# DLRM tower on one core: tables rounded by ScalarE straight from their rows, a fifth pair of table buffers, other orders of loads and of work

## The chip, the cores and the metric

The kernel runs on one NeuronCore of one Trainium2 chip. The metric is the device time of one execution in microseconds (us); the times given are medians of several executions. Five engines work in parallel, each through its own queue in order, and wait for each other through semaphores: TensorE (PE in the rows; PEld are its weight loads), VectorE (DVE), ScalarE (ACT), GpSimd (POOL) and SyncE (SP), which here only issues DMAs.

## What is computed

512 samples each have 26 ids, one into each of 26 embedding tables (rows of 128 floats, 1000 to 125000 rows), and one dense vector of 128. All 351 dot products between the 27 vectors of a sample, followed by the dense vector, go through three dense layers:

```python
e = jnp.stack([tbl_0[ids[:, 0]], ..., tbl_25[ids[:, 25]]], axis=1)
combined = jnp.concatenate([sparse_x, dense_x[:, None, :]], axis=1)
interact = jnp.einsum('bfd,bgd->bfg', combined, combined)
z = interact[:, _TRIU_I, _TRIU_J]
h = jnp.concatenate([z, r_dense_x], axis=1)
h = jnp.maximum(h @ W_top1 + b_top1, 0.0)
h = jnp.maximum(h @ W_top2 + b_top2, 0.0)
y = h @ W_top3
```

## The kernel before

The batch is four tiles of 128 samples, t = 0 to 3. A feature's vectors reach the transposed tile `xt` in one of two ways.

**Looked up.** Eleven small tables are loaded whole and multiplied by one-hot matrices on TensorE. They form seven units (`UNITS`, u = 0 to 6). Units 0 to 3 hold two tables each, for all four tiles; unit 4 holds one table for all tiles; units 5 and 6 hold one each, for tiles 1 to 3. A table is cut into 8 (units 5 and 6: 10) chunks of 128 rows. For each chunk a one-hot matrix of the unit's ids is made, on VectorE (`hot_dve`, a ring of 6 buffers) or, for the chunks listed in `BY_ACT`, on ScalarE in two steps (`distance`, then `hot_act`). To keep the precision of fp32, a table is split into an upper part `table_hi` and a rest `table_lo`, both fp32r, and each chunk is two matmuls, L354 and L356. The split takes three steps before the change: VectorE masks the raw rows into `upper` (`mask_table`, L589), ScalarE copies `upper` into `table_hi` (`copy_upper`, L740), and VectorE subtracts `upper` from the raw rows in two halves (`rest_of_table`, L601). Raw rows live in a ring of three buffers in `raws`, `table_hi` and `table_lo` in a ring of four (`TABLE_RING`); a buffer of it comes free when TensorE is through with the unit that used it. The first half of table 0 is used raw, in fp32 (L346).

**Gathered.** The other features of each tile come by indirect DMAs that GpSimd issues one after another (L309), 62 in all: 17 for tile 0 and 15 for each of tiles 1 to 3, number 0 to 61 in this text. One gather brings 128 rows of one table into `x`; TensorE transposes them in groups of one to four (`turn_groups`, L373, `bank_t`), and ScalarE or VectorE copies a group to `xt`. A group's transposes wait for the landing of their own gathers. Tile 3's last three groups hold gathers 55 to 57, 58 to 60 and 61.

For each tile, `grams` (L393) forms the dot products, 64 matmuls, and the result is copied to `raws` and turned through DRAM (`turn_grams` on SyncE) into `zt`, the operand of `layer_1_pairs` (L436). The last tile is turned on TensorE instead (`fold`, `turn_pairs`). `layer_1_dense` (L426), `layer_2` (L450) and `layer_3` (L459) follow; `move_h1` and `move_h2` add the bias and clip.

The order is written out by hand for every engine. TensorE's, before:

```python
grams(0); look_up(5, ...); turn_groups(1, range(2, GROUPS[1])); look_up(6, ...)
turn_groups(2, range(0, 2)); grams(1); layer_1(0, True)
turn_groups(2, range(2, GROUPS[2])); layer_2(0, 0); grams(2); layer_2(0, 1); layer_1(1, True)
...
turn_groups(3, range(3, 4)); layer_2(2, 0); turn_groups(3, range(4, GROUPS[3])); layer_2(2, 1); grams(3)
```

Ahead of that it works through the units 0 to 4, with one group of tile 0 between one unit and the next (two during unit 1). SyncE's queue of loads starts with the ids, tables 0 to 3 and unit 1's ids, then the dense input and the ids of all other units, then tables 4 and 5, the weights around table 6, and tables 7 to 10. A table's load waits until the raw buffer three tables earlier has been subtracted from.

## Time and profile before

| | us |
|---|---|
| median of 3 executions | 108.17 (107.87 to 108.22) |
| the profiled execution | 107.8 |
| its span, first to last instruction | 106.0 |

| engine | busy us in the span | share |
|---|---|---|
| TensorE | 97.9 | 92% |
| VectorE | 68.6 | 65% |
| ScalarE | 59.2 | 56% |
| GpSimd | 65.1 | 61% |

Times in rows count from the start of the span. The busy times of TensorE overlap each other at their ends, so that the distance between two starts says more than a duration. GpSimd's share leaves out the short issue step between two gathers, though the engine does nothing else then.

### The profile page before, as it was taken

How to read it: one execution, taken by the hardware profiler on the slowest of the kernel's cores; microseconds unless marked ns; L12 is line 12 of the kernel's file. 1: busy time of each engine (PE TensorE's matmuls, PEld its weight loads, DVE VectorE, ACT ScalarE, POOL GpSimd, SP SyncE). 2: the span in 40 equal slices, each digit the busy share in tenths (PEclk: the TensorE clock that was granted, in tenths of full speed). 3: DMA queues.
4: the chain of work that ended last, by engine and by line, in shares of the span. 5: the costliest groups of instructions: out<-in, count | busy, mean ns of one | idle time of the engine just before them, and what ended most of it. 6: DMA issues, size and time to landing. Idle time of an engine off the chain costs nothing.

```text
span 106.0 us, 2510 instructions
## 1 busy us (share of the span) xinstructions
PE 97.9 (92%) x995; PEld 84.6 (80%) x995; DVE 68.6 (65%) x133; ACT 59.2 (56%) x91; POOL 65.1 (61%) x69
## 2 busy tenths in 40 slices
PE   5999996789979999999996999999899999999892
PEld 5975884468848888889995989999799899958890
DVE  4999999998899699998536626523810323196211
ACT  4467769749999998599644046241704113272021
POOL 2777777877787877787777777777777730000000
DMA  2999999999476511012173412444164210000000
GB/s 48 345 336 386 371 351 381 399 341 367 144 262 170 211 53 48 29 49 56 49 202 94 100 49 56 176 123 119 50 223 109 65 49 0 6 0 0 6 0 1
DMA packets 8537, 15.44 MB, mean 146 GB/s; under 512 B 3821, under 2 KB 4717, under 8 KB 8526
## 3 DMA queue, kind: packets, MB, share of 16 engines
q1 hardware_dynamic: 6398, 10.96, 30.1%
q0 software_dynamic: 1984, 4.07, 13.7%
q10 hardware_dynamic: 144, 0.26, 1.1%
q8 instruction: 8, 0.13, 0.5%
q14 instruction: 3, 0.02, 0.1%
HBM read 13.95 MB, written 1.33 MB: 144 GB/s over the span
## 4 chain that ended last, share of the span: by engine, by line
PE 69%; DVE 19%; issue 5%; DMA 3%; ACT 1%; DVEq 0%
PE bank_a L393 15%; PE bank_m L436 10%; DVE hot_dve L580 9%; PE bank_a L354 7%; PE bank_a L356 7%; PE bank_m L450 6%; PE bank_m L354 5%; PE bank_t L373 5%; PE bank_m L356 5%; DVE table_lo L601 5%; DVE upper L589 4%; PE bank_m L426 4%; DMA id_rows<-in_onehot_ids 3%; PE bank_t L459 2%; PE bank_a L402 1%
## 5 line engine op out<-in xcount | busy, mean ns | idle before, releaser
L309 POOL DMA_INDIRECT x<-in_table,ids_sb x62 | 64.4, 1039 | 20.0 <-issue 18.0
L580 DVE TENSOR_SCALAR hot_dve<-id_rows,row_id 128x1024 fp32r<-128x1024 int16 (+2 forms) x50 | 27.3, 594 | 0.7 <-PE bank_m L356 0.5
L354 PE MATMUL bank_a<-hot_dve,table_hi 128*128 128x512 f32 x46 | 19.1, 416 | 2.7 <-DVE hot_dve L580 2.6
L356 PE MATMUL bank_a<-hot_dve,table_lo 128*128 128x512 f32 x46 | 18.0, 392 | 0.0
L393 PE MATMUL bank_a<-xt 128*64 128x54 f32 x512 | 15.8, 223 | 0.2 <-issue 0.2
L393 PEld LDWEIGHTS bank_a<-xt 128*64 128x64 f32 x512 | 15.3, 138 | 0.8 <-issue 0.6
L601 DVE TENSOR_TENSOR table_lo<-raws,upper 128x512 fp32r<-128x512 f32 (+1 forms) x20 | 13.9, 714 | 2.0 <-PE bank_a L356 1.8
L570 DVE COPY raws<-bank_a 32x216 f32<-32x216 f32 (+2 forms) x20 | 9.3, 464 | 7.5 <-PE bank_a L393 5.5
L354 PEld LDWEIGHTS bank_a<-hot_dve,table_hi 128*128 128x128 f32 x46 | 8.6, 188 | 6.4 <-DVE hot_dve L580 4.4
L740 ACT CAST table_hi<-upper 128x1024 fp32r<-128x1024 f32 (+2 forms) x11 | 11.4, 1053 | 3.3 <-DVE upper L589 3.3
L436 PE MATMUL bank_m<-upper,w1p_sb 128*128 128x128 f32 x96 | 12.4, 276 | 0.5 <-ACT upper L767 0.5
L717 ACT COPY raws<-bank_a 32x216 f32<-32x216 f32 (+2 forms) x20 | 8.1, 403 | 7.7 <-PE bank_a L393 4.7
L436 PEld LDWEIGHTS bank_m<-upper,w1p_sb 128*128 128x128 f32 x96 | 11.5, 192 | 0.7 <-DVE upper L646 0.7
L726 ACT ACTIVATE distance<-id_rows,minus_row 128x1024 int16<-128x1024 int16 (+2 forms) x10 | 10.1, 1006 | 1.5 <-DMA id_rows<-in_onehot_ids 1.4
L731 ACT ACTIVATE hot_act<-distance,ones 128x1024 fp32r<-128x1024 int16 (+2 forms) x10 | 10.0, 1002 | 0.3
L356 PEld LDWEIGHTS bank_a<-hot_dve,table_lo 128*128 128x128 f32 x46 | 8.7, 188 | 1.8 <-issue 0.2
L717 ACT COPY xt<-bank_t 128x512 f32<-128x512 f32 (+2 forms) x12 | 6.7, 562 | 5.8 <-PE bank_t L373 5.8
L354 PE MATMUL bank_m<-hot_dve,table_hi 128*128 128x384 f32 (+1 forms) x25 | 9.1, 364 | 1.0 <-DVE hot_dve L580 1.0
L758 ACT ACTIVATE upper<-bank_m,b_sb 128x128 f32<-128x128 f32 x8 | 2.5, 364 | 12.4 <-PE bank_m L436 12.4
L570 DVE COPY xt<-bank_t 128x512 f32<-128x512 f32 (+1 forms) x6 | 3.8, 630 | 8.6 <-PE bank_t L373 8.6
L373 PE MATMUL bank_t<-ident,x 128*128 128x128 f32 x62 | 9.0, 272 | 0.0
L356 PE MATMUL bank_m<-hot_dve,table_lo 128*128 128x384 f32 (+1 forms) x25 | 8.8, 351 | 0.0
(53 smaller groups left out, 117.3 us busy)
## 6 DMA issues: line engine op xcount, KB each, us to landing
raws<-in_table SPq DMA_DIRECT2D x8, 512.0 KB, 6.6
raws<-in_table SPq DMA_DIRECT2D x2, 640.0 KB, 4.2
x<-in_table,ids_sb POOLq DMA_INDIRECT x62, 3.0
grams<-raws SPq DMA_DIRECT2D x2, 432.0 KB, 2.6
id_rows<-in_onehot_ids SPq DMA_DIRECT2D x3, 256.0 KB, 8.4
w1p_sb<-in_w_pairs SPq DMA_DIRECT2D x1, 768.0 KB
whole<-in_table SPq DMA_DIRECT2D x2, 256.0 KB, 4.4
w_sb<-in_w SPq DMA_DIRECT2D x1, 512.0 KB
```

What stands on the lines that cost most here:

```text
L309: pool.indirect_dma_start(x[t % 2][:, s - min(K_OF[t % 2::2]), :], None, tables[f][:, :], bass.IndirectOffsetOnAxis(ap=ids_sb[:, t, f:f + ...
L354: pe.matmul(to, table_hi[(k - 1) % TABLE_RING][:, cols], hot[:, i * width:(i + 1) * width], start=(c == 0), stop=False)
L356: mm = pe.matmul(to, table_lo[(k - 1) % TABLE_RING][:, cols], hot[:, i * width:(i + 1) * width], start=False, stop=(c == CHUNKS[u] - 1))
L373: mm = pe.transpose(bank_t[:, n % 2, i * P:(i + 1) * P], x[t % 2][:, s - min(K_OF[t % 2::2]), :], ident[:, :])
L393: mm = pe.matmul(bank_a[PAIR * FP * a:PAIR * FP * (a + 1), q, PAIR * SLOTS * r:PAIR * SLOTS * (r + 1)], xt[:, t, p:p + PAIR, :], xt[:, t, ...
L436: mm = pe.matmul(bank_m[:, n // 2, (n % 2) * P:(n % 2 + 1) * P], w1p_sb[:, j, n * P:(n + 1) * P], zt[t % 2][:, :, j, :], start=False, stop ...
L570: return dve.tensor_copy(o, i)
L580: dve.tensor_scalar(hot_dve[n % RING_DVE][:, 0:width], id_rows[u][:, :], row_id[CHUNKS[u]][:, c:c + 1], None, ALU.is_equal).then_inc(hot_d ...
L601: rest = dve.tensor_tensor(table_lo[(k - 1) % TABLE_RING][:, cols], source[:, cols], upper[n % 2][:, cols], ALU.subtract)
L717: return act.copy(o, i)
L726: act.activation(distance[:, 0:width], id_rows[u][:, :], ACT.Abs, bias=minus_row[CHUNKS[u]][:, c:c + 1]).then_inc(distance_ready, 1)
L740: act.copy(table_hi[(k - 1) % TABLE_RING][:, 0:width], upper[n % 2][:, 0:width]).then_inc(hi_ready, 1)
```

## The change

1. **Rounding.** `mask_table`, its eleven instructions on VectorE and the two `upper` buffers are gone. `round_table` on ScalarE waits for the table's load and copies the raw rows to `table_hi`, rounding them to fp32r; `rest_of_table` on VectorE waits for that and subtracts `table_hi`. TensorE waits for `lo_ready` alone. `pairs`, `zt` and `h1`, which lay in `upper`, now lie in `raws` behind the dot products.
2. **A fifth pair** of table buffers: `TABLE_RING` is 5.
3. **One-hot matrices.** Chunk 7 of units 1 to 3 moves from ScalarE to VectorE.
4. **Loads by need.** SyncE's queue puts the ids of a unit ahead of its tables, the dense input behind table 7, all weights behind table 10.
5. **Orders.** Nine warm-up matmuls in place of twelve. `grams(1)` stands ahead of `turn_groups(2, range(0, 2))`, with the copies on the two other engines to match. `turn_groups(3, range(1, 2))` moves behind the four `layer_1_dense(2, n)`. ScalarE copies the dense input to `xt` later. VectorE makes three one-hot matrices of unit 6 ahead of its copy of tile 1's last group.
6. **A finer wait.** In `layer_1_dense`, for t > 0, the first two matmuls wait for `h2_dve` and the last two for `h2_act`; before, all waited for both.

```diff
-BY_ACT = [[5], [5, 7], [5, 7], [5, 7], [5], [5], [5]]
+BY_ACT = [[5], [5], [5], [5], [5], [5], [5]]
-RAWS, TABLE_RING, RING_DVE, RING_ACT = 3, 4, 6, 2
-WARM_UP = 12
+RAWS, TABLE_RING, RING_DVE, RING_ACT = 3, 5, 6, 2
+WARM_UP = 9
...
             load_table(3)
-            sp.dma_start(dense_t[:, :, :, :], dense).then_inc(dense_loaded, 16)
-            for u in range(2, len(UNITS)):
-                load_id_rows(sp, u)
+            load_id_rows(sp, 2)
             load_table(4)
             load_table(5)
+            load_id_rows(sp, 3)
+            load_table(6)
+            load_id_rows(sp, 4)
+            load_table(7)
+            sp.dma_start(dense_t[:, :, :, :], dense).then_inc(dense_loaded, 16)
...
-            pe.wait_ge(hi_ready, SPLITS.index(k) + 1)
             pe.wait_ge(lo_ready, SPLITS.index(k) + 1)
...
-                        pe.wait_ge(h2_dve, t)
-                        pe.wait_ge(h2_act, t)
+                if n % 2 == 0 and t > 0:
+                    pe.wait_ge((h2_dve, h2_act)[n // 2], t)
...
-            turn_groups(2, range(0, 2))
-
-            grams(1)
+
+            grams(1)
+            turn_groups(2, range(0, 2))
...
-            turn_groups(3, range(1, 2))
             for n in range(C1):
                 layer_1_dense(2, n)
-            turn_groups(3, range(2, 3))
+            turn_groups(3, range(1, 3))
...
-            def mask_table(k):
-                n, source = SPLITS.index(k), table_rows(k)
-                dve.wait_ge(table_loaded[k] if k > 0 else rest_loaded, 16)
...
-                dve.tensor_scalar(upper[n % 2].bitcast(U32)[:, 0:source.shape[1]], source.bitcast(U32), HIGH_BITS, None,
-                                  ALU.bitwise_and).then_inc(upper_ready, 1)
...
-                rest = dve.tensor_tensor(table_lo[(k - 1) % TABLE_RING][:, cols], source[:, cols], upper[n % 2][:, cols],
-                                         ALU.subtract)
+                dve.wait_ge(hi_ready, n + 1)
+                rest = dve.tensor_tensor(table_lo[(k - 1) % TABLE_RING][:, cols], source[:, cols],
+                                         table_hi[(k - 1) % TABLE_RING].bitcast(F32)[:, cols], ALU.subtract)
...
-            def copy_upper(k):
-                n, width = SPLITS.index(k), table_rows(k).shape[1]
-                act.wait_ge(upper_ready, n + 1)
+            def round_table(k):
+                n, source = SPLITS.index(k), table_rows(k)
+                act.wait_ge(table_loaded[k] if k > 0 else rest_loaded, 16)
                 if k >= TABLE_RING:
...
-                act.copy(table_hi[(k - 1) % TABLE_RING][:, 0:width], upper[n % 2][:, 0:width]).then_inc(hi_ready, 1)
+                act.copy(table_hi[(k - 1) % TABLE_RING][:, 0:source.shape[1]], source).then_inc(hi_ready, 1)
```

On VectorE, from the last one-hot matrices of unit 0 through most of unit 1; before, with a mask (`upper<-raws`) ahead of each table's subtractions:

```order
L580 TENSOR_SCALAR hot_dve<-id_rows,row_id 128x1024 x3
L589 TENSOR_SCALAR upper<-raws 128x1024
L601 TENSOR_TENSOR table_lo<-raws,upper 128x512 x2
L589 TENSOR_SCALAR upper<-raws 128x1024
L601 TENSOR_TENSOR table_lo<-raws,upper 128x512 x2
L580 TENSOR_SCALAR hot_dve<-id_rows,row_id 128x1024 x2
L589 TENSOR_SCALAR upper<-raws 128x1024
L601 TENSOR_TENSOR table_lo<-raws,upper 128x512
L580 TENSOR_SCALAR hot_dve<-id_rows,row_id 128x1024
L601 TENSOR_TENSOR table_lo<-raws,upper 128x512
```

And the same place of VectorE's queue after the change:

```order
L581 TENSOR_SCALAR hot_dve<-id_rows,row_id 128x1024 x2
L591 TENSOR_TENSOR table_lo<-raws,table_hi 128x512 x4
L581 TENSOR_SCALAR hot_dve<-id_rows,row_id 128x1024 x3
L591 TENSOR_TENSOR table_lo<-raws,table_hi 128x512
L581 TENSOR_SCALAR hot_dve<-id_rows,row_id 128x1024
L591 TENSOR_TENSOR table_lo<-raws,table_hi 128x512
```

The masks are gone, and three one-hot matrices of unit 1 come ahead of table 4's subtractions instead of two.

On TensorE, from the last matmuls of unit 6 to the second group of layer 1's matmuls for tile 0, before:

```order
L354 MATMUL bank_m<-hot_dve,table_hi 128x384
L356 MATMUL bank_m<-hot_dve,table_lo 128x384
L373 MATMUL bank_t<-ident,x 128x128 x8
L393 MATMUL bank_a<-xt 64x54 x64
L426 MATMUL bank_m<-dense_t,w1d_sb 128x128
L436 MATMUL bank_m<-upper,w1p_sb 128x128 x3
```

The same place of TensorE's queue after the change:

```order
L358 MATMUL bank_m<-hot_dve,table_hi 128x384
L360 MATMUL bank_m<-hot_dve,table_lo 128x384
L397 MATMUL bank_a<-xt 64x54 x64
L377 MATMUL bank_t<-ident,x 128x128 x8
L428 MATMUL bank_m<-dense_t,w1d_sb 128x128
L438 MATMUL bank_m<-raws,w1p_sb 128x128 x3
```

The eight transposes of tile 2 (gathers 32 to 39) have changed places with the dot products of tile 1.

## Rows read from the trace of the kernel before

**Rows 1.** TensorE in order of time: start, us, what, idle before and its releaser

```profile
17.00 0.50 PE L354 MATMUL bank_a<-hot_dve,table_hi 128*128 128x512 f32 x1 [0.94 <-DVE hot_dve L580]
...
26.69 0.49 PE L373 MATMUL bank_t<-ident,x 128*128 128x128 f32 x3
...
31.65 0.50 PE L354 MATMUL bank_a<-hot_dve,table_hi 128*128 128x512 f32 x1 [0.78 <-DVE hot_dve L580]
...
57.42 0.45 PE L354 MATMUL bank_m<-hot_dve,table_hi 128*128 128x384 f32 x1 [0.98 <-DVE hot_dve L580]
```

**Rows 2.** TensorE's waits by releaser: total us, times, longest

```profile
PE bank_a L354 <- DVE hot_dve L580: 2.6, 4, 0.9
```

**Rows 3.** TensorE in order of time, the groups of tiles 2 and 3 and what follows

```profile
62.24 3.94 PE L393 MATMUL bank_a<-xt 128*64 128x54 f32 x128 [0.19 <-issue]
...
69.79 0.93 PE L373 MATMUL bank_t<-ident,x 128*128 128x128 f32 x7
...
77.12 0.46 PE L426 MATMUL bank_m<-dense_t,w1d_sb 128*128 128x128 f32 x2 [0.55 <-ACT whole L763]
...
85.09 2.84 PE L436 MATMUL bank_m<-upper,w1p_sb 128*128 128x128 f32 x24
87.77 0.49 PE L373 MATMUL bank_t<-ident,x 128*128 128x128 f32 x3
...
90.30 3.94 PE L393 MATMUL bank_a<-xt 128*64 128x54 f32 x128
```

**Rows 4.** GpSimd in order of time, gathers number 13, 18, 19, 46, 60

```profile
20.06 1.52 POOL L309 DMA_INDIRECT x<-in_table,ids_sb  x1 [0.30 <-issue]
...
27.23 1.27 POOL L309 DMA_INDIRECT x<-in_table,ids_sb  x1 [0.30 <-issue]
28.80 1.53 POOL L309 DMA_INDIRECT x<-in_table,ids_sb  x1 [0.30 <-issue]
...
66.13 0.95 POOL L309 DMA_INDIRECT x<-in_table,ids_sb  x1 [0.30 <-issue]
...
83.61 0.95 POOL L309 DMA_INDIRECT x<-in_table,ids_sb  x1 [0.30 <-issue]
```

**Rows 5.** DMA issues from 83.5 to 84.8 us: KB, median us to landing

```profile
x<-in_table,ids_sb POOLq DMA_INDIRECT x1, 2.5
```

**Rows 6.** Gather 46 alone: us to landing

```profile
DMA to landing us min/median/max: 2.6/2.6/2.6
```

**Rows 7.** The gathers by stretch: us, busy time of GpSimd in them (count)

```profile
2.80:19.90 17.10, 13.29 (x13) 1.00 1.02 366
20.00:48.20 28.20, 22.47 (x19) 1.00 0.54 175
48.30:86.00 37.70, 28.65 (x30) 1.00 0.38 105
```

**Rows 8.** VectorE in order of time: its first one-hot matrices, two masks

```profile
4.32 2.75 DVE L580 TENSOR_SCALAR hot_dve<-id_rows,row_id 128x1024 fp32r<-128x1024 int16 x4 [0.20 <-DMA id_rows<-in_onehot_ids]
...
20.78 0.69 DVE L589 TENSOR_SCALAR upper<-raws 128x1024 uint32<-128x1024 uint32 x1
...
29.52 0.69 DVE L589 TENSOR_SCALAR upper<-raws 128x1024 uint32<-128x1024 uint32 x1
```

**Rows 9.** Groups by shape: count | busy us, mean ns | idle before

```profile
L580 DVE TENSOR_SCALAR hot_dve<-id_rows,row_id 128x1024 fp32r<-128x1024 int16 x25 | 17.7, 749 | 0.2 <-DMA id_rows<-in_onehot_ids 0.2
L589 DVE TENSOR_SCALAR upper<-raws 128x1024 uint32<-128x1024 uint32 x8 | 5.7, 714 | 0.0
L740 ACT CAST table_hi<-upper 128x1024 fp32r<-128x1024 f32 x8 | 8.2, 1051 | 2.6 <-DVE upper L589 2.6
L726 ACT ACTIVATE distance<-id_rows,minus_row 128x1024 int16<-128x1024 int16 x7 | 8.1, 1155 | 1.4 <-DMA id_rows<-in_onehot_ids 1.4
```

**Rows 10.** TensorE at the start: the warm-up, then the first look-ups

```profile
1.12 5.49 PE L318 MATMUL bank_m<-ones 128*128 128x128 f32 x24 [1.12 <-DVE ones L654]
6.40 3.73 PE L346 MATMUL bank_a<-hot_dve,whole 128*128 128x512 f32 x8
```

More of the change, by code:

```diff
@@ L107, in dlrm_tower @@
         raw = [raws[:, raw_end[i] - in_ring(RAWS, i):raw_end[i]] for i in range(RAWS)]
-        upper = [sb(f"upper{i}", [P, max(chunks_of[k] for k in SPLITS[i::2]) * DIM]) for i in range(2)]
         table_hi = [sb(f"table_hi{i}", [P, in_ring(TABLE_RING, i)], F32R) for i in range(TABLE_RING)]
@@ L263, in _ @@
             sp.dma_start(b2_sb[:, :], b2).then_inc(weights_loaded, 16)
-            for k in range(7, TABLES):
-                load_table(k)
             def turn_grams(t):
@@ L659, in _ @@
             dve.memset(xt[:, :, :, SLOTS:], 0.0).then_inc(pads_ready, 1)
-            make_hot(0, range(0, 4))
-            split_table(1)
-            split_table(0)
-            make_hot(0, range(4, 7))
-            split_table(2)
-            split_table(3)
+            make_hot(0, range(0, 5))
+            rest_of_table(1, 0)
+            rest_of_table(1, 1)
+            rest_of_table(0, 0)
+            rest_of_table(0, 1)
+            make_hot(0, range(5, 7))
+            rest_of_table(2, 0)
+            rest_of_table(2, 1)
+            rest_of_table(3, 0)
+            rest_of_table(3, 1)
             unit_and_tables(1, 4, 5)
             unit_and_tables(2, 6, 7)
-            make_hot(3, range(0, 2))
-            mask_table(8)
+            make_hot(3, range(0, 3))
             rest_of_table(8, 0)
-            make_hot(3, range(2, 4))
+            make_hot(3, range(3, 4))
             rest_of_table(8, 1)
-            make_hot(3, range(4, 6))
+            make_hot(3, range(4, 7))
             make_hot(4, range(0, 2))
-            mask_table(9)
             rest_of_table(9, 0)
@@ L679, in _ @@
             rest_of_table(9, 1)
-            make_hot(4, range(4, 7))
-            split_table(10)
+            make_hot(4, range(4, 6))
+            rest_of_table(10, 0)
+            make_hot(4, range(6, 7))
+            rest_of_table(10, 1)
             make_hot(5, range(0, 3))
@@ L686, in _ @@
             make_hot(5, range(5, 9))
+            make_hot(6, range(0, 3))
             move_groups(dve, copy, xt_dve, 1, range(2, GROUPS[1]))
-            make_hot(6, range(0, 9))
+            make_hot(6, range(3, 9))
+            move_strips(dve, copy, gram_dve, 1, (0, 1))
             move_groups(dve, copy, xt_dve, 2, range(0, 2))
-            move_strips(dve, copy, gram_dve, 1, (0, 1))
             move_h1(0)
@@ L778, in _ @@
             make_hot(0, 5)
-            copy_upper(1)
-            copy_upper(0)
+            round_table(1)
+            round_table(0)
+            round_table(2)
+            round_table(3)
             make_hot(1, 5)
-            copy_upper(2)
-            copy_upper(3)
+            round_table(4)
+            move_groups(act, copy, xt_act, 0, range(0, 1))
+            move_look_ups(0)
+            round_table(5)
+            make_hot(2, 5)
+            move_groups(act, copy, xt_act, 0, range(1, 2))
+            round_table(6)
+            move_groups(act, copy, xt_act, 0, range(2, 3))
+            move_look_ups(1)
+            round_table(7)
+            make_hot(3, 5)
+            round_table(8)
+            move_groups(act, copy, xt_act, 0, range(3, 4))
+            move_look_ups(2)
+            make_hot(4, 5)
+            round_table(9)
             act.wait_ge(dense_loaded, 16)
@@ L816, in _ @@
             move_look_ups(6)
+            move_strips(act, copy, gram_act, 1, (2, 3))
             move_groups(act, copy, xt_act, 2, range(0, 2))
-            move_strips(act, copy, gram_act, 1, (2, 3))
             move_h1(0)
```

69 lines of the change are left out of this document (20 added, 49 removed).

## The prediction

> **What bounds the kernel now.** I read TensorE's queue in order of time first, since it is busy for 92% of the span. It waits in few places. From the first look-up of unit 1 to the last of unit 3 it waits for one-hot matrices of VectorE [rows 1]: 2.6 us in four waits [rows 2], of which 0.78 ahead of unit 2's fifth chunk. Another wait of 0.98 us stands at the head of unit 6 [rows 1]. Later there are 0.19 us ahead of `grams(1)` and 0.55 us ahead of tile 1's layer 1 [rows 3]. That is 4.3 us in all, so TensorE and, in the front half, VectorE make the chain.
>
> The second thing to read is GpSimd. It is no link of that chain, but its queue is never empty: 62 gathers, each followed by 0.30 us of issue [rows 4]. Gather 60 starts at 83.61 and takes 2.5 us to landing [rows 5], so it is there at 86.1. Its group is transposed at 87.77 [rows 3]. **The slack is 1.6 us.** For gather 46, the last of tile 2, it is 66.13 + 2.6 = 68.7 [rows 4, 6] against transposes that start at 69.79 and last 0.93 [rows 3]; the slot is the last of seven, so the slack is again some 1.7 us. Whatever TensorE gains ahead of these groups, it can keep only that much, unless the gathers come earlier too.
>
> **The change part by part.**
>
> *Rounding and one-hot matrices, VectorE.* Removed: eight masks of 714 ns [rows 9], one of half the width and two wider ones (0.55 and 2 x 0.82), 7.9 us in all. Added: three one-hot matrices of 749 ns [rows 9], 2.2 us. VectorE is 5.7 us lighter. *ScalarE.* Three `distance` steps of 1155 ns [rows 9] and three second steps that take as long go, 6.9 us; a rounding copy is taken as long as the copy of `upper`, 1051 ns [rows 9], since its size and types are the same.
>
> *What of it reaches TensorE.* I walk the queues with these durations. VectorE starts at 4.32 and makes a matrix each 0.66 us [rows 8], five by 7.7; ScalarE has rounded table 1 by then (its matrix ends at 6.7, plus 1.05). Four subtractions end at 9.8, two matrices at 11.0, table 2's halves at 12.2, table 3's (its rounding waits for the load, landing at 11.7) at 14.0. Unit 1's first matrix is then ready at 14.7; TensorE took it at 17.00 before [rows 1]. TensorE ends unit 0 near 14.7 and transposes until 15.1. From there VectorE needs 7.2 us for unit 1's seven matrices and four halves, and TensorE 7.8 us for unit 1, so TensorE no longer waits: unit 1 ends near 22.9 where it ended at 26.69 before [rows 1]. That is **3.8 us**. In unit 2 the wait of 0.78 goes [rows 1]; ScalarE's rounding of table 7 may come 1 us late for VectorE there, but not for TensorE, whose matrices are in a ring of six. Lead: 4.6 to 4.9 us.
>
> *Fifth pair.* Tables 6 and 7 no longer wait for unit 0 and 1 to be used up as closely; that is in the walk. The two waits of VectorE that end it stand in no chain once the ring is deeper. *Loads by need.* 832 KB go behind table 4, which lands near 14 where it landed at 16.8; the weights come after table 10, near 38 us, and are first needed at 60. Nothing waits.
>
> *Unit 6.* Three of its matrices are made ahead of a copy: the 0.98 us [rows 1] go. *`grams(1)` first.* Here a wait is added. The last look-up has to be copied by ScalarE (0.82 us and its start), and no transposes cover that: 1.1 us in place of 0.19 [rows 3]. But gathers 32 to 39 would not have landed then: number 39 is there at 59.8, and TensorE passes unit 6 at some 55. *Finer wait.* The 0.55 us ahead of tile 1's layer 1 go [rows 3]. *`turn_groups(3, ...)`.* Same work, later by one matmul block; nothing. *Warm-up.* The warm-up's 24 instructions follow each other at 0.21 us, half speed, and the look-ups that follow start at 6.40 [rows 10]. With nine, TensorE starts at 5.1, at half speed until 6.3 if the clock rises where it rose; it gains 0.5 us, and would lose 1.5 us if it rose 3 us later. Both ends lie inside the front's lead, which isn't kept anyway.
>
> *Where the lead ends.* TensorE would reach tile 2's last seven transposes at 64.7, 5 us earlier than now [rows 3], but gather 46 is there at 68.7. From there to gather 60's group TensorE needs 87.77 - 69.79 = 18.0 us less the 0.55, 17.4, and the gathers 83.61 - 66.13 = 17.5 us [rows 3, 4]. So it arrives with hardly any slack, and gather 60 releases it at 86.2 instead of 87.77. Behind that the work is the same: **-1.6 us**, if the gathers keep their times.
>
> *Do they?* The 30 gathers after 48.3 us take 28.65 us, 0.955 each; the 13 before 19.9 take 13.29 and the 19 from 20 to 48.2 take 22.47 [rows 7]. At 0.955 each these 32 would take 30.6, so 5.2 us are lost while VectorE makes and masks. Two of the longest, 1.52 and 1.53 us, end at 21.58 and 30.33 [rows 4], each 0.1 us behind the end of a mask (20.78 + 0.69 and 29.52 + 0.69) [rows 8]: 0.57 us each over 0.955. A third behind a wider mask lost 0.24. The masks cost 1.4 us at the least. The next longest, number 18 with 1.27 us [rows 4], ends behind a one-hot matrix. The three new matrices can cost 0.32 us each the same way, 1.0 us, and their neighbours fall otherwise. I take **-0.4 us**. Bounds: all 5.2 us go, or every one of the 31 behind the first loses what number 18 lost, 31 x 0.32 = 9.9, 4.7 more than now.
>
> The Trainium skill, "SBUF — State Buffer", section "Who interferes with whom", says that a DVE `tensor_scalar` in a two-port mode takes the port pair that GpSimd needs, for the whole instruction, and that `tensor_tensor` doesn't keep descriptors from being written. By that rule the loss goes with the time in masks and matrices, 28.6 us before and 22.9 after, and the gathers would gain 5.2 x 5.7 / 28.6 = 1.0 us instead of 0.4. The two rows that end with a mask agree with it; that gathers among three matrices in a row take only 0.96 to 1.03 us does not.
>
> *Sum.* The profiled execution took 107.8 us with a span of 106.0. 106.0 - 1.6 - 0.4 = 104.0 of span, 105.8 us of time. The median lay 0.4 us above that execution: 106.2.
>
> **The rivals.**
>
> *Gathers speed up more.* If they lose 2 us less or better, TensorE's own work becomes the bound. Its gains are 4.7 in the front, 0.98, 0.55, less 0.9 for the new wait: 5.3 us at most, 102.9 us. With 2 to 3 us from the gathers the time is 104.6 to 103.6. For: the masks are a quarter of VectorE's long stretches. Against: matrices and subtractions alternate as before.
>
> *The front's lead isn't there.* ScalarE now stands between load and subtraction, and its queue holds copies that wait for TensorE. If each of the six tables from 4 to 9 came 0.7 us late for TensorE, the lead would shrink to 0.5 or so before the 0.98 and 0.55 are added; with the new wait the gain at gather 46 is near 1. Time 107.2. Against: the walk has VectorE ahead by 0.4 us or more in unit 2 and further from there.
>
> *The gathers get slower (the other side).* Without masks, VectorE alternates matrix, half, matrix, half for 15 us, a period of 1.27 us against 1.25 of a gather with its issue; a gather may then meet a matrix every time. From 1.6 us of added loss on, 0.05 us for each of the 32, the slack of 1.6 us is eaten and the kernel is slower. At 0.32 for each of the 31, the time is 108.2 - 1.6 + 4.7 = 111.3; at 0.25 each it is 109.1. Against: before, this pattern cost 0.23 us on the mean, masks included, and only in its stretch.
>
> *The clock falls.* TensorE now waits for gathers 43 to 46 in bits of about 1 us from 65 to 68.5. In this trace no wait is longer than that and the steps stay at full speed behind each. If the clock fell to its half level, the start shows the price: about 5 us at half speed [rows 10], 2.5 us lost. Time 108.7. The Trainium skill, "TensorE: Matmul & The Clock Gate", section "HAM oscillation — how this bites in real kernels", tells that pauses of TensorE between bursts of matmuls can throw it back to the half clock, each time anew. No wait in this trace shows it.
>
> **How the numbers follow.** Forecast, gather-bound with -1.2 to +1.2 around the sum (105.3 to 107.3): 0.62. More from the gathers (103.0 to 105.2): 0.17. No lead in front (107.0 to 108.0): 0.10. Slower gathers (107.8 to 111): 0.07. Clock: 0.04. The predicted time is 106.2. A range from 104.2 to 107.8 leaves out about 0.17. A measurement here tells 0.3%, 0.3 us, from no change. Faster by more: the first, the second and most of the third, 0.87. Within: 0.04. Slower: 0.09.
>
> **What would show it.** Right: in the profile after, TensorE has no wait for `hot_dve` between 15 and 60 us; it waits near 65 to 68.5 with nothing done on the other engines, ahead of the transposes of gathers 44 to 46, and again a little before gather 60's; the last gather starts at 84.5 (84.87 now) and the distance from gather 60's transposes to the end is 18.2 us as now. The mean gather from 20 to 48 us takes about 1.16 us. Wrong: `lo_ready` or the rounding copy ends TensorE's waits in units 1 to 3 (the second rival); the last gather starts before 83 (the first) or after 86 (the third); steps of 0.21 us between 128-wide matmuls behind 65 us (the clock). The forecast also falls if the gathers' landings, not their starts, move, since the loads compete with them only in front.

## The result, and the profile after

| | before | after |
|---|---|---|
| median, us | 108.08 (107.87 to 108.22, 4 executions) | 104.03 (103.29 to 104.1, 4 executions) |
| the profiled execution | 107.8 | 104.05 |
| its span | 106.0 | 102.3 |

The ratio is 0.961, with a 95% interval of 0.9565 to 0.9658: 4.05 us or 3.9% faster. The forecast was 106.2 with a range from 104.2 to 107.8. The sign is right, the gain is twice the forecast one, and the time lies 0.2 us below the range. Where executions of one kernel lie more than 1.5% above its fastest, its ratio leaves them out. The experiments were timed later, beside the kernel before at 107.9 us (107.88 to 107.93) instead of 108.08; a difference of a few tenths between two kernels is given by their ratios as well.

The page of the kernel after begins with the busy time of each engine:

```profile
PE 96.3 (94%) x989; PEld 83.6 (82%) x989; DVE 63.5 (62%) x125; ACT 52.6 (51%) x85; POOL 62.9 (61%) x69
```

TensorE's waits, by what ended them (total us, times, longest), are now these:

```profile
PE bank_m L322 <- DVE ones L637: 1.1, 1, 1.1
PE bank_a L397 <- issue: 1.0, 1, 1.0
PE bank_t L377 <- DMA x<-in_table,ids_sb: 1.0, 1, 1.0
PE bank_m L438 <- ACT raws L756: 0.5, 1, 0.5
```

The line for `hot_dve` [rows 2] is gone, and so is the wait for `whole` [rows 3]. TensorE in order of time (start, us, what, idle before and its releaser), at the places of [rows 1, 3]:

```profile
23.00 0.49 PE L377 MATMUL bank_t<-ident,x 128*128 128x128 f32 x3
...
56.39 3.94 PE L397 MATMUL bank_a<-xt 128*64 128x54 f32 x128 [1.04 <-issue]
...
64.77 0.94 PE L377 MATMUL bank_t<-ident,x 128*128 128x128 f32 x6
66.72 0.33 PE L377 MATMUL bank_t<-ident,x 128*128 128x128 f32 x1 [1.01 <-DMA x<-in_table,ids_sb]
...
80.89 2.94 PE L438 MATMUL bank_m<-raws,w1p_sb 128*128 128x128 f32 x24
83.68 0.73 PE L377 MATMUL bank_t<-ident,x 128*128 128x128 f32 x3
...
86.55 3.94 PE L397 MATMUL bank_a<-xt 128*64 128x54 f32 x128
```

Read it against [rows 1, 3]. The transposes that end unit 1 start at 23.00 instead of 26.69, 3.7 us earlier. The last seven transposes of tile 2 start at 64.77 instead of 69.79, 5.0 us earlier. The seventh is gather 46's, and waits until it is there at 66.72; before, it had been there for 1.7 us. `grams(2)` behind it starts at 67.86 instead of 71.54, so 1.3 of the 5.0 us are lost here, most of them the wait of 1.01. `grams(3)` starts at 86.55 instead of 90.30, 3.75 us earlier, which is all of the difference of the spans. The clock's row is 9 in all 40 slices of the page.

GpSimd in order of time, gathers number 46 and 61 [rows 4 has 46 and 60]:

```profile
64.09 0.94 POOL L313 DMA_INDIRECT x<-in_table,ids_sb  x1 [0.30 <-issue]
...
82.80 0.94 POOL L313 DMA_INDIRECT x<-in_table,ids_sb  x1 [0.30 <-issue]
```

Gather 46 starts 2.04 us earlier than in [rows 4], and the last one at 82.80, where the prediction had 84.87 for before and 84.5 for after. The gathers by stretch (us, busy time of GpSimd in them, count, clock, DMA), numbers 0 to 12 and 13 to 31, as in the first two lines of [rows 7]:

```profile
2.90:19.90 17.00, 13.24 (x13) 1.00 0.94 327
20.00:46.20 26.20, 20.31 (x19) 1.00 0.66 214
```

The first thirteen take what they took, 13.24 against 13.29. The next nineteen take 20.31 instead of 22.47, 1.07 us each instead of 1.18. Here the forecast went wrong, and **the question for the experiments is why these nineteen gathers gained 2.16 us, and whether the rest of the account (gathers release TensorE at 46 and 60) is true.**

The chain that ended last has a link that the prediction did not name (start, us, what):

```profile
64.09 2.58 DMA x<-in_table,ids_sb
66.72 0.33 PE bank_t L377
...
72.88 2.53 DMA grams<-raws
...
79.26 1.59 DMA raws<-grams
80.89 2.94 PE bank_m L438 x24
84.08 0.33 PE bank_t L377
```

Gather 46 releases `grams(2)`, and tile 2's way through DRAM then ends at 79.26 + 1.59 = 80.85, just when TensorE comes to its layer 1; the weight load there had waited 0.32 us. Gather 60 starts at 81.55. With the 2.5 us of [rows 5] it would be there at 84.05, an estimate, and its transpose follows at 84.08, after a wait of 0.26 us of its weight load. Both paths hang on GpSimd, and each holds TensorE by 0.3 us or less, so this changes no number of the forecast.

### The profile page after: what moved, and what is told of

It is laid out like the page before. It is cut to its first block, busy times and chain, and to the rows that moved or that the text cites. A ratio compares the mean times of both kernels' runs of the same rounds, so it can differ in the third digit from the quotient of the medians.

```text
span 102.3 us, 2446 instructions
## 1 busy us (share of the span) xinstructions
PE 96.3 (94%) x989; PEld 83.6 (82%) x989; DVE 63.5 (62%) x125; ACT 52.6 (51%) x85; POOL 62.9 (61%) x69
## 4 chain that ended last, share of the span: by engine, by line
PE 79%; DMA 7%; SPq 3%; DVE 3%; issue 3%; POOL 2%; ACT 1%; DVEq 0%
PE bank_a L358 13%; PE bank_a L397 13%; PE bank_a L360 13%; PE bank_m L438 6%; PE bank_m L358 6%; PE bank_t L377 6%; PE bank_m L360 5%; PE bank_m L322 4%; PE bank_a L350 4%; PE bank_m L452 4%; SPq L287 3%; DVE raws L571 3%; DMA x<-in_table,ids_sb 3%; DMA grams<-raws 2%; POOL x L313 2%
## 5 line engine op out<-in xcount | busy, mean ns | idle before, releaser
L313 POOL DMA_INDIRECT x<-in_table,ids_sb x62 | 62.1, 1002 | 20.2 <-issue 18.0
L581 DVE TENSOR_SCALAR hot_dve<-id_rows,row_id 128x1024 fp32r<-128x1024 int16 (+2 forms) x53 | 29.9, 609 | 0.6 <-PE bank_m L360 0.6
L571 DVE COPY raws<-bank_a 32x216 f32<-32x216 f32 (+7 forms) x25 | 9.9, 408 | 10.4 <-PE bank_a L397 10.0
L591 DVE TENSOR_TENSOR table_lo<-raws,table_hi 128x512 fp32r<-128x512 f32 (+1 forms) x20 | 13.9, 708 | 1.7 <-ACT table_hi L729 1.7
L705 ACT COPY raws<-bank_a 32x216 f32<-32x216 f32 (+6 forms) x24 | 8.7, 374 | 12.3 <-PE bank_a L397 10.1
L438 PE MATMUL bank_m<-raws,w1p_sb 128*128 128x128 f32 x96 | 12.5, 277 | 0.6 <-ACT raws L756 0.5
L438 PEld LDWEIGHTS bank_m<-raws,w1p_sb 128*128 128x128 f32 x96 | 11.5, 192 | 1.0 <-DVE raws L629 0.7
L729 ACT CAST table_hi<-raws 128x1024 fp32r<-128x1024 f32 (+1 forms) x10 | 10.9, 1092 | 2.3 <-DMA raws<-in_table 2.3
L377 PEld LDWEIGHTS bank_t<-ident,x 128*128 128x128 f32 x62 | 7.5, 140 | 2.8 <-DMA x<-in_table,ids_sb 1.5
L747 ACT ACTIVATE raws<-bank_m,b_sb 128x128 f32<-128x128 f32 x8 | 2.5, 364 | 12.3 <-PE bank_m L438 12.3
L452 PE MATMUL bank_m<-raws,w_sb 128*128 128x128 f32 x56 | 7.7, 280 | 0.0
```

Of the source, the lines that this page charges most:

```text
L313: pool.indirect_dma_start(x[t % 2][:, s - min(K_OF[t % 2::2]), :], None, tables[f][:, :], bass.IndirectOffsetOnAxis(ap=ids_sb[:, t, f:f + ...
L377: mm = pe.transpose(bank_t[:, n % 2, i * P:(i + 1) * P], x[t % 2][:, s - min(K_OF[t % 2::2]), :], ident[:, :])
L438: mm = pe.matmul(bank_m[:, n // 2, (n % 2) * P:(n % 2 + 1) * P], w1p_sb[:, j, n * P:(n + 1) * P], zt[t % 2][:, :, j, :], start=False, stop ...
L452: mm = pe.matmul(layer_2_bank(t, m), w2_sb[:, n, m * P:(m + 1) * P], h1[:, n, :], start=(n == 0), stop=(n == C1 - 1))
L571: return dve.tensor_copy(o, i)
L581: dve.tensor_scalar(hot_dve[n % RING_DVE][:, 0:width], id_rows[u][:, :], row_id[CHUNKS[u]][:, c:c + 1], None, ALU.is_equal).then_inc(hot_d ...
```

## Experiments

### Are the gathers the end of the lead?

Two kernels leave out one gather or three behind number 32, so that all later ones can come 1.25 us earlier for each; a third kernel does it to the kernel before. The transpose of a gather that is left out reads the rows of gather 32, so the output lacks those features. The edit, in `drop1` (in `drop3` the 1 is a 3):

```diff
+        def source_of(t, s):
+            return K_OF[2] if t == 2 and s <= K_OF[2] + 1 else s
...
                 for s in range(K_OF[t], SLOTS):
+                    if source_of(t, s) != s:
+                        continue
...
-                    for i, s in enumerate(groups(t)[g]):
+                    for i, s in enumerate(source_of(t, s) for s in groups(t)[g]):
```

> The kernel after with one gather fewer: gather 33 (tile 2, first group) is left out and its transpose reads the rows of gather 32, so the output differs there. Theory 1 (after the change the chain ends through the gathers): gathers 34 to 61 start 1.25 us earlier; TensorE waited 1.01 us for gather 46, so the time falls by 1.0 us to 103.0 and the wait is gone. Rival (TensorE's own work, or the look-ups, end the chain): within 0.3 us of 104.0.

> The same with three gathers fewer (33 to 35, whose transposes read the rows of gather 32). Theory 1: the gathers lead by 3.75 us and TensorE's own path behind gather 46 has no slack left, so no more than with one gather fewer, 102.8 to 103.0. Rival (gathers bind all the way to gather 60 and TensorE has slack): another 1 us or more, 101 to 102.

> The kernel before with gather 33 left out in the same way. Theory 1: the gathers had 1.6 us of slack there, so nothing changes, 108.1 within 0.3. Rival (they bound it already, through a queue or a landing): 107.1 or less.

| | us | to the kernel before |
|---|---|---|
| one gather fewer, after | 102.91 (102.82 to 103.03) | 0.9544 [0.9528, 0.9560] |
| three fewer, after | 102.13 (101.92 to 102.29) | 0.9467 [0.9449, 0.9486] |
| one fewer, before | 107.91 (107.78 to 108.11) | 1.0005 [0.9996, 1.0015] |

The same edit takes 1.1 us from the kernel after (0.7 by the ratios; in the traces `grams(3)` and the last gather start 1.24 us earlier) and nothing from the kernel before. So GpSimd's queue was not binding and is now: this part of the account holds. With three fewer the kernel wins another 0.8 us, where I had expected next to nothing more. Its later gathers are 2.5 us earlier than after and not 3.75 (gather 46 at 61.52, the last at 80.26), since its first thirteen took 14.10 us. TensorE waits for no gather in it. Its places:

```profile
64.72 0.93 PE L382 MATMUL bank_t<-ident,x 128*128 128x128 f32 x7
65.48 1.06 PE L457 MATMUL bank_m<-raws,w_sb 128*128 128x128 f32 x8
66.47 3.94 PE L402 MATMUL bank_a<-xt 128*64 128x54 f32 x128
...
84.58 3.94 PE L402 MATMUL bank_a<-xt 128*64 128x54 f32 x128
```

All seven transposes now run in one piece from the same start, 64.72. `grams(2)` starts 1.39 us earlier than after (67.86) and `grams(3)` 1.97 earlier. **TensorE's own limit is thus near 102.1 us, not the 102.9 of my first rival, and the gathers still cost the kernel after 1.9 us.**

### What made the gathers faster: the masks?

`masks_tt` is the kernel before, with its masks of the same size made by another form of instruction, which takes 1209 ns instead of 714 for 128x1024. It copies whole rows, so `table_lo` is zero and the output lacks the lower bits:

```diff
-                dve.tensor_scalar(upper[n % 2].bitcast(U32)[:, 0:source.shape[1]], source.bitcast(U32), HIGH_BITS, None,
-                                  ALU.bitwise_and).then_inc(upper_ready, 1)
+                dve.tensor_tensor(upper[n % 2][:, 0:source.shape[1]], source, source, ALU.max).then_inc(upper_ready, 1)
```

> The kernel before with each mask replaced by tensor_tensor max(raw, raw) of the same size, so upper is the whole row and table_lo is zero: the output lacks the lower bits. The instruction takes two operands and about 0.4 us longer each. Theory 1 (a tensor_scalar keeps a gather out until it ends, a tensor_tensor does not): the busy time of gathers 0 to 31 falls from 35.8 to 34.5 us or less, no gather of units 1 to 3 takes 1.5 us, though VectorE is busier; the time is 109 to 111 since VectorE is 4 us later in front. Rival (any busy VectorE, or the alternation, holds them): 35.5 us or more.

`masks_back` is the kernel after with an instruction of the masks' form and size ahead of each pair of subtractions:

```diff
                 dve.wait_ge(hi_ready, n + 1)
+                if half == 0:
+                    dve.tensor_scalar(table_lo[(k - 1) % TABLE_RING][:, 0:source.shape[1]], source, 1.0, None,
+                                      ALU.mult).then_inc(dummy_done, 1)
+                    dve.wait_ge(dummy_done, n + 1)
```

> The kernel after with eleven dummy tensor_scalars of the masks' shape on VectorE (raw rows times 1.0 into table_lo, which the subtraction then overwrites), one ahead of each table's first subtraction. Theory 1 (the masks held the gathers up): the gathers from 13 to 31 lose 1.5 to 2.5 us again, the last starts at 84.3 to 85.3 instead of 82.8, and the time is 105.5 to 107. Rival A (it was not the masks but the place of the one-hot matrices): the last gather starts within 0.5 us of 82.8. Rival B (VectorE's own lateness decides): waits of TensorE for one-hot matrices in units 1 to 3 take over, the last gather is at 83, and the time is over 106 with no wait for a gather.

`orders_only`, `split_back` and `v2` come from further below, but their gathers belong here. The nineteen gathers 13 to 31, in order: `orders_only` (before, with masks), `masks_tt`, `masks_back`, `split_back`, `v2` (the last two without masks).

```profile
20.20:48.40 28.20, 22.43 (x19) 1.00 0.64 209
```

```profile
20.30:46.30 26.00, 20.32 (x19) 0.95 0.62 198
```

```profile
20.15:47.40 27.25, 21.57 (x19) 1.00 0.66 213
```

```profile
21.20:47.40 26.20, 20.52 (x19) 1.00 0.62 199
```

```profile
20.05:47.40 27.35, 21.58 (x19) 1.00 0.62 208
```

Before has 22.47, after 20.31. New loads and orders with the masks kept leave 22.43, so they did nothing here. With the masks in the other form, in one execution, these gathers take 20.32, though VectorE was busier (74.4 us instead of 68.6). That looks like the gain of the whole change, but it is not. VectorE is later in `masks_tt` and makes its last masks beside gathers 31 and 34, and the thirty gathers behind the nineteen take longer than the 28.65 us of [rows 7]:

```profile
46.40:86.00 39.60, 30.17 (x30) 1.00 0.35 100
```

All 62 take 64.0 us there and 64.4 before, and the last one starts at 84.53, only 0.3 us earlier than before. Nor does the other form let every gather through. VectorE, then GpSimd:

```profile
43.86 1.47 DVE L589 TENSOR_TENSOR upper<-raws 128x1280 f32<-128x1280 f32 x1
```

```profile
44.36 1.80 POOL L309 DMA_INDIRECT x<-in_table,ids_sb  x1 [0.30 <-issue]
```

This gather (number 31) ran beside nothing but `tensor_tensor` of VectorE until 0.05 us before its end, and took 1.80 us, 0.86 more than the shortest, 0.94. It ended 0.83 us behind the mask in which it started. Gather 34 did the same, and gather 8 lost 0.56 beside a mask of 128x1024. Seven other gathers had started 0.13 us ahead of such a mask; they took 1.01 or 1.02 us and ended 0.33 us before the mask did. In the kernel before, gathers 18 and 24 started with 0.45 and 0.47 us of a subtraction left, and ended 0.82 and 0.83 us behind it. So a gather that starts inside an instruction of either form waits for its end.

The form matters for a gather under way. In the kernel before, gathers 13, 15, 19 and 21 all started with 0.14 or 0.15 us of a half subtraction left and a matrix next. Behind the matrix, 15 and 21 had another subtraction and took 0.96 us each; 13 and 19 had a mask, took 1.52 and 1.53 [rows 4], and ended 0.1 us behind it.

How much the masks cost is therefore less sure than one pair of numbers says. Put back into the kernel after, they take 1.26 us of the 2.16 away again (forecast 1.5 to 2.5). But `v2`, which has no masks, took 21.58 in its execution, as much as `masks_back`, and `v1`, whose instructions are the same up to unit 6, took 20.45. One execution was profiled of each kernel. The four with masks of the old form took 21.6 to 22.5 us (before 22.47, `before_drop1` 22.42), the eight without and with the structure of after 19.5 to 21.6. **The masks are the likely cause of one to two of the 2.16 us; the rest is left to where the gathers happen to start.** The three one-hot matrices that came to VectorE cost nothing that shows: with them back on ScalarE these gathers take 20.52, not less. Against a spread of 2 us that does not exclude a few tenths.

The Trainium skill, "SBUF — State Buffer", section "Who interferes with whom", says that a `tensor_scalar` can enter a mode that shuts GpSimd out for the whole instruction, and that a `tensor_tensor` with both inputs in SBUF contends with GpSimd's reads. The rows agree with both, if a gather's start is where it reads, which no run shows. They do not agree with a loss in proportion to VectorE's time: three matrices were added at no loss that shows. A look at the steps shows how that can be. GpSimd and then VectorE, from the alternation of matrix and half table:

```profile
16.40 0.96 POOL L313 DMA_INDIRECT x<-in_table,ids_sb  x1 [0.30 <-issue]
17.67 0.96 POOL L313 DMA_INDIRECT x<-in_table,ids_sb  x1 [0.30 <-issue]
```

```profile
16.47 0.74 DVE L581 TENSOR_SCALAR hot_dve<-id_rows,row_id 128x1024 fp32r<-128x1024 int16 x1
17.13 0.68 DVE L591 TENSOR_TENSOR table_lo<-raws,table_hi 128x512 fp32r<-128x512 f32 x1
17.73 0.74 DVE L581 TENSOR_SCALAR hot_dve<-id_rows,row_id 128x1024 fp32r<-128x1024 int16 x1
```

A gather with its issue takes 1.27 us here, and so does a pair of matrix and half: each gather starts just ahead of a matrix, at the same place every time, and takes 0.96 us. The third rival had feared that such a step would meet a matrix each time; here it misses the bad place each time. That the two fall into step by themselves is what I take from the rows: a gather that is held ends at a fixed distance, some 0.8 us, behind the instruction in which it started. In `ring4` and `v2` gather 19 started with 0.64 us of a matrix left and took 1.45, and the next took 1.02 again. No run forces the other phase throughout. In `late2` below the gathers start 2.85 us later, and all 62 take 61.5 us against 62.1 after.

`masks_back` took 107.43 us (106.99 to 107.71), ratio 0.9954 [0.9930, 0.9978], above the forecast. That is 3.4 of the 4.05 us, while its last gather starts only 1.43 later than after, at 84.23. Its TensorE waits again in the front, and the seven transposes start behind the landing of gather 46, which is there at 68.1:

```profile
PE bank_a L359 <- DVE hot_dve L582: 1.4, 2, 1.0
PE bank_a L359 <- DVE table_lo L596: 1.2, 1, 1.2
```

```profile
69.94 0.93 PE L378 MATMUL bank_t<-ident,x 128*128 128x128 f32 x7
```

So here VectorE's lateness sets the time, as rival B said, though the last gather is not at 83. That masks hold the gathers as well costs this kernel nothing, since TensorE comes later still.

`masks_tt` itself took 111.26 us in its one run, with four waits of TensorE of 2.54, 0.40, 0.78 and 1.36 us in the front, since its masks of 128x1024 are 0.50 us longer each; its clock fell to 0.5 to 0.7 for two slices behind the first of them.

### The matrices of chunk 7

```diff
-BY_ACT = [[5], [5], [5], [5], [5], [5], [5]]
+BY_ACT = [[5], [5, 7], [5, 7], [5, 7], [5], [5], [5]]
```

with `make_hot` called for chunk 7 on ScalarE where it was before, and no longer on VectorE.

> The kernel after with chunk 7 of units 1 to 3 made on ScalarE again (three one-hot matrices fewer on VectorE). Theory 2 (the gathers fall into step with VectorE's alternation of matrix and half, so the three matrices cost them nothing; what cost was the masks): gathers 13 to 31 keep 20.3 us of busy time within 0.6, the last gather starts at 82.4 to 83.2, time 103.6 to 104.4. Rival (each new matrix costs a gather 0.32 us, as the prediction took it): 1 us less of busy time, time 103.2 or less.

It took 105.19 us (104.69 to 105.9), ratio 0.9729 [0.9691, 0.9767], 1.2 us more than after and outside both forecasts. TensorE waits 0.57, 0.37, 0.20 and 0.33 us for matrices, and the seven transposes start at 68.50, 3.7 us later than after and behind gather 46's landing. VectorE waits 7.9 us for the rounding, in five waits, instead of 1.7 in two. So the move is needed for the lead, not because of its cost to VectorE but because ScalarE's two steps of 1.15 us each stood between a table and its rounding; 1.16 us of ScalarE's lateness is a wait for table 5's load, which the execution of after did not have. The gathers 0 to 12 took 14.02 us in this execution instead of 13.24, and the first started at 3.29 instead of 3.00, for a reason I did not find; so its last gather (84.07) is no measure of the matrices, the nineteen above are.

### The parts alone

`round_only` is the kernel before with ScalarE's rounding and nothing else: ring of four, old split of chunks, old loads and orders (table 4's rounding goes one place up in ScalarE's queue). `orders_only` is the opposite: the masks stay, and loads, warm-up, orders and the finer wait are the new ones. The core of `round_only`:

```diff
-                act.wait_ge(upper_ready, n + 1)
+                act.wait_ge(table_loaded[k] if k > 0 else rest_loaded, 16)
...
-                act.copy(table_hi[(k - 1) % TABLE_RING][:, 0:width], upper[n % 2][:, 0:width]).then_inc(hi_ready, 1)
+                act.copy(table_hi[(k - 1) % TABLE_RING][:, 0:width], source).then_inc(hi_ready, 1)
```

> The kernel before with the rounding alone: no masks, ScalarE rounds from the raw rows, a ring of four, old loads, old one-hot split, old orders (only table 4's rounding stands one place earlier on ScalarE, ahead of a copy). Theory 1 (gathers bind once the front is ahead, and masks held them up): the busy time of gathers 0 to 31 falls from 35.8 to 33.5 to 34.5 us, TensorE waits for gather 39 ahead of grams(1), and the time is 104.6 to 105.6. Rival (the fifth buffer, the loads or the new split are needed for the lead): TensorE still waits for one-hot matrices in units 1 to 3, time 106 to 107.5.

> The kernel before with the loads by need, nine warm-up matmuls, the new orders and the finer wait, and nothing of the rounding, the ring or the split. Theory 1: the waits of 0.98 and 0.55 us go, one of 0.9 comes ahead of grams(1); the gathers keep their times (last start 84.5 to 85.1) and 107.2 to 107.7 us result. Rival (the orders carry the gain): 106 or less.

Rounding alone: **132.53 us** (132.25 to 132.66), ratio 1.228 [1.225, 1.230]. Both theories were far off. VectorE's and ScalarE's longest waits in it:

```profile
DVE table_lo L588 <- ACT table_hi L723: 37.1, 8, 8.8
```

```profile
ACT xt L700 <- PE bank_t L373: 13.5, 7, 6.1
ACT xt L733 <- PE bank_m L356: 13.1, 3, 6.8
...
ACT hot_act L714 <- PE bank_a L356: 12.0, 3, 5.8
```

It is a circle. In ScalarE's queue a rounding stands behind a copy or a matrix that waits for TensorE, TensorE waits for the matrices that VectorE makes, and VectorE waits with its next subtraction for the rounding. The second rival of the prediction is a mild form of this circle, at 107.2 us. In the kernel after it is gone. Neither the fifth pair nor the new split alone breaks it, since `ring4` and `split_back` run without the one or the other. That leaves the new orders (ScalarE rounds table 6 ahead of the copies of tile 0's third group and of unit 1, before behind them); no run has rounding and orders with the old ring and split together. TensorE's mean clock was 0.909, so part of the 24.6 us is the clock.

Orders alone: 108.53 us (108.37 to 108.71), ratio 1.0050 [1.0033, 1.0067], slower by 0.5% where 107.2 to 107.7 us was forecast. The waits of 0.98 and 0.55 are gone as forecast, but a wait of 1.35 us for the dense copy ahead of `grams(0)`, one of 1.60 ahead of unit 1, and the 1.04 ahead of `grams(1)` take their place. Without a lead in the front, these orders only move waits. Neither part is worth anything alone; with the ring and the split they gain 4.05 us together.

> The kernel after with four pairs of table buffers. Theory 1 (the front's lead is larger than what can be kept): roundings 6 to 8 wait for TensorE and the lead shrinks by 1 to 2 us, of which 0 to 1 reach the end: 104.0 to 104.9, and TensorE's wait for gather 46 is shorter. Rival (the fifth pair carries the gain, since ScalarE's queue would otherwise close the circle between the three engines): 106 or more.

`TABLE_RING` = 4 in the kernel after: 104.65 us (104.56 to 104.94), ratio 0.9692 [0.9676, 0.9708]. The fifth pair is worth 0.6 us (0.9 by the ratios). VectorE waits for the rounding seven times, 2.6 us in all, instead of twice and 1.7, and TensorE comes to the seven transposes at 65.91, 1.1 later; the wait for gather 46 hides some of it (0.89 us in place of 1.01).

### Later gathers, and two small moves

`late2` is the kernel after with GpSimd's queue held until the first one-hot matrix, which moves gather 0 from 3.00 to 5.85:

```diff
             pool.wait_ge(ids_loaded, 16)
+            pool.wait_ge(hot_dve_ready, 1)
```

> The kernel after with GpSimd waiting for VectorE's first one-hot matrix before its first gather, 2.0 to 2.1 us later. Theory 1 (gather-bound with slope 1, and the gathers fall into step with VectorE's alternation wherever they start): the last gather starts 1.7 to 2.3 us later, time 105.7 to 106.4. Rival (the short gathers of the kernel after were a lucky alignment): the busy time of gathers 0 to 31 rises by 1 us or more, time 107 or more. Rival (not gather-bound): under 105.

The last gather starts at 85.14, 2.34 later than after. Ten executions gave 106.35 to 109.1, median 107.7; the ratio, 0.991 [0.988, 0.994], is from the fastest five. Only one is inside the forecast of theory 1. Three of them with a mean clock of 1.0 took 106.35, 106.81 and 107.02, and the others, at 0.984 or 0.968, took 107.3 and more. The first kind is near what the gathers' delay alone gives (104.03 + 2.34 = 106.4), and the gathers lost nothing, so the rival of a lucky alignment has the time but not its cause. The profiled one shows the second kind:

```profile
66.66 0.30 PE L378 MATMUL bank_t<-ident,x 128*128 128x128 f32 x1 [0.21 <-DMA x<-in_table,ids_sb]
67.83 0.33 PE L378 MATMUL bank_t<-ident,x 128*128 128x128 f32 x1 [0.87 <-DMA x<-in_table,ids_sb]
69.08 0.48 PE L378 MATMUL bank_t<-ident,x 128*128 128x128 f32 x1 [0.92 <-DMA x<-in_table,ids_sb]
69.35 1.92 PE L453 MATMUL bank_m<-raws,w_sb 128*128 128x128 f32 x8
71.19 4.48 PE L398 MATMUL bank_a<-xt 128*64 128x54 f32 x128
```

Three waits with one transpose between them, the longest 0.92 us, and the granted clock fell to the lower of its two levels (1.2 GHz) for a part of what follows, 0.83 on the mean from 66.0 to 70.5: `layer_2` takes 1.92 us instead of 1.06 and `grams(2)` 4.48 instead of 3.94, 1.4 us. In the kernel after there is a single wait of 1.01 us at this place, in `v1` below there are two, 0.96 and 0.81, and the clock stays up in both profiled executions. The Trainium skill, "TensorE: Matmul & The Clock Gate", section "HAM oscillation — how this bites in real kernels", tells that pauses between bursts of matmuls bring the clock down. The rows of `late2` agree, though the pauses in the section's example are longer than any here.

`v1` moves chunk 7 of unit 4 to ScalarE, to spare VectorE a matrix where gathers 25 to 28 are long; `v2` has the first group of tile 2 ahead of `grams(1)` besides, to fill its wait (in both, `make_hot` for that chunk moves from VectorE's order to ScalarE's, behind the last rounding):

```diff
-BY_ACT = [[5], [5], [5], [5], [5], [5], [5]]
+BY_ACT = [[5], [5], [5], [5], [5, 7], [5], [5]]
...
+            turn_groups(2, range(0, 1))
...
             grams(1)
-            turn_groups(2, range(0, 2))
+            turn_groups(2, range(1, 2))
```

> The kernel after with chunk 7 of unit 4 on ScalarE, made behind round_table(10) where ScalarE is idle. Gathers 25 to 28 lost 1.7 us over 0.95 each beside the narrower matrices of unit 4. Theory 2: they lose up to 1 us less, the last gather starts at 81.8 to 82.8, time 103.0 to 104.0. Rival (these losses come from the wide subtractions): no change, 104.0.

> v1, and the first group of tile 2 (gathers 32 to 35) is transposed ahead of grams(1), in TensorE's wait of 1.04 us for ScalarE's last copy. Theory 1 (gather 46 ends the chain): nothing beyond v1. Rival (TensorE's own path has become the bound in v1): 0.4 us less than v1.

`v1`: 105.0 us (104.74 to 106.32), ratio 0.9725 [0.9694, 0.9755], no gain. Gathers 25 to 28 take 5.26 us together, in the kernel after 5.49 (the longest 1.87 and 1.96), so taking that matrix away is no cure, and its last gather starts at 83.64. `v2`: 106.06 us (104.3 to 108.27) in four executions, of which three had a mean clock of 0.984 or less. The wait ahead of `grams(1)` fell from 1.04 to 0.60, but gather 46 starts at 65.25, 1.16 later than after, and TensorE waits three times for gathers, 0.21, 1.04 and 0.84 us. The page's clock row has the price, a dip to 5 and 7 tenths behind 67 us:

```profile
PEclk9999999999999999999999999957999999999999
```

TensorE comes to the seven transposes at 64.70 in `v1` and 64.58 in `v2`, against 64.77 after, so its lead hardly differs; the gathers are later against it. Then one wait becomes two or three, and the clock can fall. Of the kernels that do the whole work, none beat the kernel after.

## Why the prediction was right in sign and wrong in size

**Front: right.** Unit 1 ends at 23.0 (22.9 by the walk), and TensorE has no wait for `hot_dve` at all. At the seven transposes of tile 2 the walk said 64.7 and the trace has 64.77. The lead comes from masks and split together; `masks_back` and `split_back` lose it each by itself.

**The 0.98, the 0.55 and the new wait: right.** The first two are gone, and 1.04 us stand ahead of `grams(1)` where 1.1 was written.

**Fifth pair, "nothing waits": nearly.** It was counted within the walk without a price; `ring4` gives 0.6 us. *Loads:* in the profiled execution nothing waits for table 4 or a later one, as said; in those of `masks_back`, `drop3`, `ring4` and `split_back` ScalarE waited 0.41 to 1.16 us for table 5.

**Where the lead ends: right.** `drop1` and `before_drop1` show that the gathers bind after and not before. The slack was sized at 1.6 us; the trace has 3.75 less the gathers' 2.07, that is 1.7.

**The gathers' own times: this step failed.** The sum had -0.4 us; the last gather came 2.07 earlier. The term was made of -1.4 for the masks and +1.0 for three new matrices. The +1.0 was the top of a range, 0.32 us for every matrix, taken from one gather behind one matrix; `split_back` shows no such cost. The -1.4 was, in its own words, the least that masks could cost, and it rests on a misreading. Number 18 with 1.27 us is not the next longest: numbers 24, 28 and 31 took 1.30, 1.34 and 1.29, and number 30 took 1.52 us and stood beside a wide mask. VectorE and GpSimd, before:

```profile
44.79 0.82 DVE L589 TENSOR_SCALAR upper<-raws 128x1280 uint32<-128x1280 uint32 x1
```

```profile
44.90 1.52 POOL L309 DMA_INDIRECT x<-in_table,ids_sb  x1 [0.31 <-issue]
```

With it the same count gives 2.0 us and not 1.4. So a lower bound that was read too low and an upper bound were added with opposite signs, and the result was called a middle. The two errors, 0.6 and 1.0 us, are most of the 1.7 by which the last gather was forecast too late (84.5 against 82.80). That the corrected sum, -2.0, meets the measured 2.07 is in part luck: kernels without masks differ by as much among themselves, and the masks put back cost 1.4 at the last gather. The first rival, with chance 0.17, had the direction, and gave 103.6 to 104.6 for 2 to 3 us from the gathers. Its argument, that masks are a quarter of VectorE's long stretches, is borne out in kind but not in size. Its argument against, that matrices and subtractions alternate as before, was worth little, since a gather in that alternation takes 0.96 us.

**The 0.4 us between execution and median** did not recur: the profiled execution after took 104.05 with a median of 104.03. With the 1.7 it makes up the miss of 2.2 us. The bounds written beside the first chance, 105.3 to 107.3, are 0.9 and 1.1 from the sum and not 1.2; that changed nothing.

**Clock: too small a chance.** It didn't fall in the kernel after, but it did in most executions of `late2` and `v2` (seven of ten, three of four), whose profiled executions have two more waits there of less than 1.1 us, and in one of four of `v1`. The 0.04 rested on single waits of that length; it should have been weighed for three in a row, which the forecast itself expected from 65 to 68.5. The price was put at 2.5 us, and the rows of `late2` show 1.4.

**What stays open.** Kernels with the structure of after spread by 0.8 us in the time of the last gather: 82.80 in after, 83.65 with the ring of four, 83.64 in `v1`. Part of it is how the first thirteen gathers fall (13.24, 13.63 and 13.91 us busy), but `v2` starts its last gather at 83.97 with a first thirteen of 13.30, and executions of one kernel differ too, 103.29 to 104.1 in after. No run tells what sets this. With it stays open how much of the 2.07 us the masks' removal gave and how much the place of the gathers. And gather 27 takes 1.96 us in after, twice the usual, in the stretch of half-width matrices and wide subtractions; `v1` shows only that it happens without the one matrix too.

## What to carry to other kernels

When a lead is gained on the bounding engine, look for the queue that never runs empty and never binds, and measure its slack at each place where it hands over: the gain stops there, and the next microsecond comes from that queue. Price a term whose range is wide by its middle and keep the ends for the range; the least for one part and the most for another, added, are no estimate. When the gain of a part is measured in one stretch, sum the other stretches too: the work that held a queue there may only have moved behind it. A rounding moved to another engine needs the order of the queues moved with it: alone it cost 24.6 us here, while the ring and the split were worth 0.6 and 1.2.

## What the runs showed of the hardware

- An indirect gather of GpSimd takes 0.94 us alone. One that starts at least 0.10 us inside a VectorE instruction of 128x1024 or 128x512 with 0.14 us or more of it left ends 0.79 to 0.83 us behind that instruction, for `tensor_scalar` and `tensor_tensor` alike: 152 of 159 such cases up to 50 us in thirteen of the traces (all but `round_only`). In the other seven a matrix and then a mask followed, both `tensor_scalar`.
- From the same start, a gather with a matrix and then a subtraction behind it took 0.96 us, and one with a matrix and then a mask 1.52 or 1.53 (gathers 15, 21 and 13, 19 of `before`). A gather that had started 0.13 us ahead of a `tensor_tensor` mask of 128x1024 ended 0.33 us before it, seven times in `masks_tt`.
- Gathers among alternating one-hot matrices and half subtractions took 0.96 us each, as the two queues ran with the same period of 1.27 us (after, 16.4 to 18.6 us).
- TensorE's granted clock fell behind three waits of 0.21, 0.87 and 0.92 us with one transpose between them (`late2`), and stayed up behind a single wait of 1.01 (after) and behind two of 0.96 and 0.81 (`v1`).
